# Layer 1 of a four-layer network in one block: projections into the attention's banks, unscaled exponentials turned, reciprocal row sums spread by matmul onto the output

## The chip, the cores and the metric

The kernel is one program on the eight cores of a Trainium2 chip (two dies of four cores). There are four images; two cores work on each, and every core runs the first three layers for its whole image on its own, with no exchange between cores. The metric is device time in microseconds of the slowest core, from one launch. Lower is better. A core's engines are TensorE (PE in the rows, with its weight loads as PEld), VectorE (DVE), ScalarE (ACT), GpSimd (POOL) and SyncE (SP, which only issues transfers here). Each engine runs its own queue in order; they meet by semaphores.

## What is computed

The reference runs four layers on `x` of shape (4, 128, 32, 32): 0, a deformable convolution with a feed-forward part; 1, a global self-attention with a position term; 2, a window attention with a depthwise convolution and a feed-forward part; 3, an attention over patch embeddings with a feed-forward part. The change is in layer 1, and for one small step in layer 0's feed-forward part. With the image as a matrix x of 128 channels by 1024 pixels, layer 1 is, written out by its formulas:

```
q = Wq x + bq        k = Wk x + bk        v = Wv x + bv
pos = rel_h + rel_w                       (128 x 1024)
score[i, j] = sum_c q[c, i] * (k[c, j] + pos[c, j])
prob = softmax over j of score
x = x + gamma * (v prob^T)
```

No scale factor is applied to the scores.

## The kernel before, in words

Channels lie on the 128 partitions, the 1024 pixels (tokens) along the free dimension. Tokens are taken in chunks of 512 (`CH`, two of them, `NCH`) and in tiles of 128 (`TILE`, eight of them, `NT`). To keep float32 precision with the faster fp32r products, a value is split into a high part (rounded to fp32r) and a low part (the difference), and a product is made as three fp32r matmuls, low by high, high by low, high by high (`three_products`, L332 to L337). Matmuls that are written in plain float32 run as two matmul records each; float32 transposes run as one.

A `Phase` is a set of buffers and semaphores; each phase holds one `nc.Block`, and between blocks all engines meet. Ahead of layer 1, `Phase.clear` also clears semaphores.

Layer 0's feed-forward part (`norm_mlp`, tag `l0m`) starts with two VectorE steps, the high part (L467, `l0m_x_high`) and the low part (L453, `l0m_x_low`) of the first half of its input. TensorE waits for both, makes the first of four hidden products (L335 to L337), and then the variance of the second half (`norm.variance`, L247), which also waits for ScalarE's squares. GpSimd has nothing to do in this block.

Layer 1 is two phases, made by `global_layer`.

`global_projections` (tag `l1p`): TensorE makes k, q and v for chunk 0, then for chunk 1 (L1085, L1086, L1088), each into a bank of its own, and then nine matmuls into a bank that nobody reads (`keep_busy`, L319), which only keep the engine busy. VectorE first adds up `pos` (L1111), then k with bias and position (L1116), v with its bias (L1118), and k's low part (L1121). ScalarE adds q's bias (L1097) and makes the high parts (L1099, L1101). GpSimd makes q's low part (L1107).

`global_attention` (tag `l1a`): the loop runs over the eight query tiles n.

- `scores(n)`: TensorE, two key halves of three 512-column products, into one of two pairs of score banks.
- `largest(n)`: VectorE, negated row maximum over 1024 keys (L1208).
- `exp(n)`: ScalarE, exponential with the maximum as bias, row sums accumulated beside it (L1254).
- `inverse(n)`: VectorE, reciprocal of the row sums (L1212).
- `normalize(n)`: the tile is scaled by the reciprocal, the first 512 keys on ScalarE (L1259), the second 512 on VectorE (L1217).
- `flips(n, f)`: TensorE, four transposes of 128 keys each (L1170) for half f, into one of two flip banks.
- `high_part(n, f)`: ScalarE, flip bank to fp32r (L1265). `low_part(n, f)`: VectorE, flip bank less the high part (L1221).
- `values(g, i)`: TensorE, for a group g of two query tiles, four of the eight key tiles, three 256-column products each (L335 to L337 into `l1a_out`).
- `residual(g)`: VectorE, x + gamma times the output of the group (L1226).

The order in each queue is written by hand. TensorE: scores 0 and 1, eight `keep_busy` matmuls, and then for each n: flips(n, 0), scores(n + 2), flips(n, 1), values for the tile pair before. flips(n, f) waits for low_part(n - 1, f), since it uses the same bank. VectorE for each n: inverse(n + 1), low_part(n, 0), normalize(n + 1), largest(n + 2), low_part(n, 1), and residual for every second n from 4. ScalarE for each n: exp(n + 1), high_part(n, 0), normalize(n + 1), high_part(n, 1). The last values are interleaved with the start of layer 2's layer norm: centre (L242), squares (L259), variance (L247), reciprocal (L277), spread over channels (`spreads`, L253), scale (L283). `spreads` is a plain float32 matmul of a broadcast column with the identity, four of them for 512 tokens.

## Time and profile before

| | us |
|---|---|
| median of 3 runs | 646.27 |
| runs | 642.88, 646.32, 646.27 |
| the profiled execution, device time | 647.21 |
| its span on the slowest core (core 4) | 645.6 |
| spans of the eight cores | 637.3 to 645.6 |

On that core TensorE is busy 573.3 us (89% of the span), VectorE 474.3 us (73%), ScalarE 365.0 us (57%), GpSimd 371.9 us (58%). The layers lie one behind the other: layer 0's convolution to about 418 us, its feed-forward part to 438, layer 1 from 439.1 to 490.7, then layers 2 and 3. A layer starts when the one before has ended, so each stretch is read by itself: what is taken from one stretch moves all the later ones by as much. Start times below are microseconds from the span's start, on core 4.

### The profile page before, as it was taken

The numbers are of one execution on the slowest core, as the hardware profiler recorded it, in microseconds if no ns is written. First come the engines' busy times: TensorE is split into PE (matmuls) and PEld (weight loads), VectorE is DVE, ScalarE is ACT, GpSimd is POOL, SyncE is SP. The second block draws the span as 40 slices with busy tenths as digits, with TensorE's granted clock in tenths as the row PEclk, the third lists the DMA queues.
The fourth block names the chain that finished last, engine by engine and source line by source line (L and its number), as shares of the span: only waits on it lengthen the run. The fifth ranks groups of instructions, "written<-read, shape, count | busy, mean of one in ns | idle before, by whom it ended". The sixth has DMA issues, their size and how long they took to land. (4 is left out here: it accounts for less than half of the span.)

```text
span 645.6 us, 15456 instructions; the slowest of 8 cores (637.3 to 645.6 us)
## 1 busy us (share of the span) xinstructions
PE 573.3 (89%) x5640; PEld 514.6 (80%) x5640; DVE 474.3 (73%) x665; ACT 365.0 (57%) x497; POOL 371.9 (58%) x227
## 2 busy tenths in 40 slices
PE   6968979899999999999999999988888658888777
PEld 5537979899999999999999999765665446566566
DVE  1876999899899999889888887765672755362734
ACT  3575565477677557656765674355765524454243
POOL 2119998799999999999999998003002212001210
PEclk9979999899999999999999999999999866999896
DMA  8200000000000000000000000091000000080000
GB/s 233 70 1 1 2 1 3 1 2 1 3 2 2 1 2 2 2 1 3 1 2 3 1 2 2 2 341 50 1 2 17 1 5 5 5 322 3 2 2 17
DMA packets 2521, 17.95 MB, mean 28 GB/s; under 512 B 784, under 2 KB 1168, under 8 KB 1936
## 3 DMA queue, kind: packets, MB, share of 16 engines
q1 hardware_dynamic: 2448, 16.97, 8.1%
q8 instruction: 47, 0.77, 0.5%
q14 instruction: 26, 0.21, 0.1%
HBM read 16.70 MB, written 0.26 MB: 26 GB/s over the span
## 5 line engine op out<-in xcount | busy, mean ns | idle before, releaser
L734 PE MATMUL l_banks<-l_vs,l_wgt_t 128*128 128x88 f32 x2304 | 347.4, 260 | 4.5 <-DVE l_picked L970 4.2
L734 PEld LDWEIGHTS l_banks<-l_vs,l_wgt_t 128*128 128x128 f32 x2304 | 345.0, 192 | 6.3 <-issue 6.2
L875 POOL TENSOR_TENSOR l_wgt<-l_hx,l_hy 128x1024 f32<-128x1024 f32 x144 | 310.0, 2172 | 23.6 <-PE l_banks L716 19.2
L716 PE MATMUL l_banks<-cst,l_wgt 128*128 128x128 f32 x1152 | 312.8, 274 | 2.1 <-POOL l_wgt L875 2.1
L815 ACT ACTIVATE l_wgt_t<-l_banks 128x1024 f32<-128x1024 f32 x144 | 147.4, 1024 | 123.7 <-PE l_banks L734 120.5
L716 PEld LDWEIGHTS l_banks<-cst,l_wgt 128*128 128x128 f32 x1152 | 203.3, 177 | 3.1 <-issue 3.1
L970 DVE TENSOR_TENSOR l_picked<-l_banks,l_pick 128x704 f32<-128x704 f32 x144 | 127.3, 884 | 33.6 <-PE l_banks L734 33.0
L976 DVE TENSOR_REDUCE l_core<-l_picked 128x8 f32<-128x792 f32 x128 | 123.5, 965 | 0.0
L942 DVE TENSOR_TENSOR l_hx<-l_om,cst 128x1152 f32<-128x1152 f32 x32 | 50.0, 1565 | 0.0
L797 ACT ACTIVATE l_hx<-l_hx 128x1152 f32<-128x1152 f32 x32 | 37.1, 1159 | 9.4 <-DVE l_hx L942 9.3
L802 ACT ACTIVATE l_hx<-l_hx 128x1152 f32<-128x1152 f32 x32 | 37.0, 1158 | 0.2
L1470 POOL TENSOR_TENSOR l2a_prob<-l2a_prob,l2a_stat 128x512 f32<-128x512 f32 x8 | 8.3, 1042 | 36.2 <-DVE l2a_stat L1612 36.2
L1107 POOL TENSOR_TENSOR l_q_low<-l1p_q,l_q_high 128x512 fp32r<-128x512 f32 x2 | 2.9, 1450 | 41.0 <-ACT l_q_high L1101 41.0
L858 POOL TENSOR_TENSOR l_hd<-l_om,cst 128x288 f32<-128x288 f32 x16 | 12.5, 781 | 18.3 <-DVE l_om L532 18.3
L1347 POOL MEMSET l_image<- 128x128 f32 (+1 forms) x2 | 0.5, 258 | 38.6 <-POOLq L1148 38.6
L202 ACT ACT_TABLE_LOAD x11 | 14.1, 1283 | 12.9 <-PEq L191 6.2
L1518 PE MATMUL l2a_work<-l2a_turned,bands 128*32 128x32 f32 x768 | 11.8, 230 | 8.8 <-issue 5.7
L1518 PEld LDWEIGHTS l2a_work<-l2a_turned,bands 128*32 128x32 f32 x768 | 10.5, 142 | 10.8 <-issue 10.8
L1803 POOL MEMSET l3f_raw<- 128x128 f32 x1 | 0.2, 205 | 32.0 <-SPq L1745 32.0
L867 POOL TENSOR_TENSOR l_hy<-l_hd,l_om 128x288 f32<-128x288 f32 x16 | 13.7, 859 | 7.5 <-ACT l_om L551 7.5
L947 DVE TENSOR_TENSOR l_pick<-l_strip,cst 128x792 f32<-128x792 f32 x16 | 17.3, 1080 | 0.0
L259 ACT ACT_TABLE_LOAD x4 | 5.1, 1283 | 19.7 <-DMA vecs<-in_vecs 8.5
(404 smaller groups left out, 805.0 us busy)
## 6 DMA issues: line engine op xcount, KB each, us to landing
bands<-in_bands SPq DMA_DIRECT2D x1, 6144.0 KB, 21.9
conv<-in_conv SPq DMA_DIRECT2D x1, 4096.0 KB, 19.1
late<-in_late SPq DMA_DIRECT2D x1, 2496.0 KB, 15.9
conv<-in_conv SPq DMA_DIRECT2D x1, 1024.0 KB, 6.2
cst<-in_cst SPq DMA_DIRECT2D x1, 876.5 KB, 9.8
x<-in_x SPq DMA_DIRECT2D x2, 256.0 KB, 4.7
early<-in_early SPq DMA_DIRECT2D x1, 344.0 KB, 6.0
rows<-in_rows SPq DMA_DIRECT2D x1, 344.0 KB, 7.8
```

The costliest lines, as they stand in the source:

```text
L202: act.activation(self.sb(f"table_{func.name}", [P, 1])[:, :], of, func)
L716: last = pe.transpose(flip[n % 2][:, p, :], wgt[:, n % 3, p].rearrange("t r x -> t (r x)"), const(cst, "ident"))
L734: last = pe.matmul(val[n % 2][:, p, 0:SC], wgt_t[:, n % 2, p, :], vs[:, g].rearrange("p c k -> p (c k)"), start=True, stop=True)
L797: act.activation(d, d, ACT.Abs).then_inc(abs_ready, 1)
L802: act.activation(d, d, ACT.Relu, scale=-1.0, bias=1.0).then_inc(hx_ready, 1)
L815: act.activation(wgt_t[:, n % 2], flip[n % 2], ACT.Copy).then_inc(evacuated, 1)
L875: pool.tensor_tensor(wgt[:, n % 3], hx[:, i % 2, u * UP:(u + 1) * UP, :].unsqueeze(2).broadcast_to([P, UP, STRIP, W]), hy[:, i % 2, u * UP ...
L942: dve.tensor_tensor(hx[:, i % 2, at:at + PP], points(om, i, 0, at, PP).unsqueeze(2).broadcast_to([P, PP, W]), const(cst, "iota_x").unsquee ...
L947: dve.tensor_tensor(pick[:, i % 2], points(located.strip, i, 0).unsqueeze(2).broadcast_to([P, HPT, NS]), const(cst, "iota_s").unsqueeze(1) ...
L970: dve.tensor_tensor(picked[:, u * UP:(u + 1) * UP], val[s][:, :, 0:SC].rearrange("p m (c k) -> p m c k", k=NS), pick[:, i % 2, u * UP:(u + ...
L976: dve.tensor_reduce(core[:, i // 2, at:at + GC], picked[:, g * PT:(g + 1) * PT].rearrange("p n c k -> p c n k"), AX.XY, ALU.add).then_inc( ...
L1518: last = pe.matmul(work[i * QUADRANT:(i + 1) * QUADRANT, n // HALF, n % HALF * W:(n % HALF + 1) * W], taps[:, n, a, i, :], turned[:, n * J ...
```

## The change

`global_projections` and `global_attention` become one phase `l1` with one block.

- The projections of k and q land in the two halves of the score banks, those of v in the two output banks. Scores of tile 0 wait for k's and q's low parts chunk by chunk, and overwrite them. The `keep_busy` matmuls go from nine and eight to six, behind scores(1).
- q with its bias is not stored: ScalarE writes the high part straight from the bank with the bias added, and VectorE makes the low part from the bank (`low_query`); GpSimd's subtraction is gone.
- `pos` is added up by GpSimd in layer 0's feed-forward block, by `aside`, and no longer by VectorE at the start of layer 1.
- Both `normalize` steps are gone. `flips` wait for the exponentials alone; `rsum` keeps the reciprocal sums of all eight tiles.
- Behind the last values of each group, two plain float32 matmuls of a broadcast `rsum` column with the identity put the reciprocals, one per token, along the free dimension into the other half of the group's output bank. ScalarE copies them to SBUF (`take_share`), and `residual` becomes two VectorE steps: output times gamma times share, and the sum with x.
- ScalarE's order is now high_part(n, 0), exp(n + 1), high_part(n, 1), with exp(1) ahead of the loop; the centre of the next norm waits for the second VectorE step of group 1.

The diff, without the parts that only move (signature, `aside` passed through, semaphore names, the copies of `value`, `high_query` and `high_key`):

```diff
+def positions(pool, pos, rel):
+
+    pool.tensor_tensor(pos[:, :].rearrange("c (h w) -> c h w", w=W), rel[:, 0:H].unsqueeze(2).broadcast_to([P, H, W]),
+                       rel[:, H:H + W].unsqueeze(1).broadcast_to([P, H, W]), ALU.add)
...
-        banks = ph.ps("banks", [P, NCH, 3, CH])
-        idle = ph.ps("idle", [P, CH])
...
-            @block.tensor
-            def _(pe):
-                for n in range(NCH):
-                    c = chunk(x, n)
-                    pe.matmul(banks[:, n, 0, :], weight(mats, "L1_WkT"), c, start=True, stop=True).then_inc(k_ready, 1)
-                    pe.matmul(banks[:, n, 1, :], weight(mats, "L1_WqT"), c, start=True, stop=True).then_inc(q_ready, 1)
-                    for i in range(per):
-                        last = pe.matmul(banks[:, n, 2, i * C:(i + 1) * C], c[:, i * TILE:(i + 1) * TILE], weight(mats, "L1_WvT"), start=True, stop=True)
-                    last.then_inc(v_ready, 1)
...
-                    pool.wait_ge(q_high, n + 1)
-                    pool.tensor_tensor(chunk(qs[1], n), q[:, n, :], chunk(qs[0], n), ALU.subtract).then_inc(q_low, 1)
...
+        qs, ks = ([ph.sb(f"{name}_{part}", [P, T], F32R) for part in ("high", "low")] for name in ("q", "k"))
+        k, v = ph.sb("k", [P, NCH, CH]), ph.sb("v", [P, NT, C])
...
+        rsum = ph.sb("rsum", [P, NT])
+        share, shared = ph.sb("share", [P, 2, GS]), ph.sb("shared", [P, 2, GS])
...
+        k_ps, q_ps, v_ps = [score[:, n, 0:CH] for n in range(NCH)], [score[:, n, CH:2 * CH] for n in range(NCH)], [out[:, n, :] for n in range(NCH)]
...
-                def scores(n):
+                def projections(n):
+                    pe.matmul(k_ps[n], weight(mats, "L1_WkT"), chunk(x, n), start=True, stop=True).then_inc(k_ready, 1)
+                    pe.matmul(q_ps[n], weight(mats, "L1_WqT"), chunk(x, n), start=True, stop=True).then_inc(q_ready, 1)
+
+                def value_projections(n):
+                    for i in range(per):
+                        last = pe.matmul(v_ps[n][:, i * C:(i + 1) * C], chunk(x, n)[:, i * TILE:(i + 1) * TILE], weight(mats, "L1_WvT"), start=True, stop=True)
+                    last.then_inc(v_ready, 1)
+
+                def scores(n, halves):
                     if n >= 2:
                         pe.wait_ge(exp_ready, n - 1)
-                    for h in range(HW // CH):
+                    for h in halves:
+                        if n == 0:
+                            pe.wait_ge(k_low, h + 1)
+                            pe.wait_ge(q_low, h + 1)
                         last = three_products(pe, score[:, n % 2, h * CH:(h + 1) * CH], [t[:, n * TILE:(n + 1) * TILE] for t in qs],
                                               [t[:, h * CH:(h + 1) * CH] for t in ks], True, True)
-                    last.then_inc(score_ready, 1)
+                    if h == 1:
+                        last.then_inc(score_ready, 1)
 
                 def flips(n, f):
-                    pe.wait_ge(prob_ready[f], n + 1)
+                    pe.wait_ge(exp_ready, n + 1)
                     if n:
                         pe.wait_ge(low, 2 * (n - 1) + f + 1)
                     for m in range(KT):
                     if i == 0:
                         pe.wait_ge(low, 2 * GT * (g + 1))
                         pe.wait_ge(v_low, 1)
-                        if g >= 2:
+                        if g < 2:
+                            pe.wait_ge(v_done, NCH)
+                        else:
                             pe.wait_ge(out_read, g - 1)
...
+                        pe.wait_ge(rsum_ready, GT * (g + 1))
+                        for j in range(GT):
+                            last = pe.matmul(out[:, g % 2, GS + j * TILE:GS + (j + 1) * TILE], rsum[:, GT * g + j:GT * g + j + 1].broadcast_to([P, P]), const(cst, "ident"),
+                                             start=True, stop=True)
                         last.then_inc(out_ready, 1)
 
-                scores(0)
-                scores(1)
-                keep_busy(pe, out[:, 0, :], idle_w, 8)
+                projections(0)
+                projections(1)
+                value_projections(0)
+                scores(0, [0])
+                value_projections(1)
+                scores(0, [1])
+                scores(1, [0, 1])
+                keep_busy(pe, flip[:, 1].rearrange("p k t -> p (k t)"), idle_w, 6)
                 for n in range(NT):
                     flips(n, 0)
                     if n + 2 < NT:
-                        scores(n + 2)
+                        scores(n + 2, [0, 1])
                     flips(n, 1)
                     if n == NT - 1:
                         pe.wait_ge(exp_ready, NT - 1)
-                        pe.wait_ge(out_read, NG // 2)
+                        pe.wait_ge(added, NG // 2)
                         nextnorm.centre(pe, 0)
...
+                def key(n):
+                    dve.wait_ge(k_ready, n + 1)
+                    dve.scalar_tensor_tensor(k[:, n, :], k_ps[n], column(vecs, "L1_bk"), chunk(pos, n), ALU.add, ALU.add).then_inc(k_done, 1)
+
+                def low_key(n):
+                    dve.wait_ge(k_high, n + 1)
+                    dve.tensor_tensor(chunk(ks[1], n), k[:, n, :], chunk(ks[0], n), ALU.subtract).then_inc(k_low, 1)
+
+                def low_query(n):
+                    dve.wait_ge(q_high, n + 1)
+                    dve.scalar_tensor_tensor(chunk(qs[1], n), q_ps[n], column(vecs, "L1_bq"), chunk(qs[0], n), ALU.add, ALU.subtract).then_inc(q_low, 1)
+
...
-                    dve.reciprocal(stat[:, n % 2, 2:3], stat[:, n % 2, 1:2]).then_inc(rsum_ready, 1)
-
-                def normalize(n):
-                    c = prob[:, n % 2, HW // 2:]
-                    dve.wait_ge(rsum_ready, n + 1)
-                    dve.tensor_scalar(c, c, stat[:, n % 2, 2:3], None, ALU.mult).then_inc(second_ready, 1)
+                    dve.reciprocal(rsum[:, n:n + 1], stat[:, n % 2, 1:2]).then_inc(rsum_ready, 1)
 
...
-                    dve.wait_ge(out_ready, g + 1)
-                    dve.scalar_tensor_tensor(c, out[:, g % 2, 0:GS], column(vecs, "L1_gamma"), c, ALU.mult, ALU.add).then_inc(out_read, 1)
-
+                    c, s = x[:, g * GS:(g + 1) * GS], shared[:, g % 2, :]
+                    dve.wait_ge(share_ready, g + 1)
+                    dve.scalar_tensor_tensor(s, out[:, g % 2, 0:GS], column(vecs, "L1_gamma"), share[:, g % 2, :], ALU.mult, ALU.mult).then_inc(out_read, 1)
+                    dve.wait_ge(out_read, g + 1)
+                    dve.tensor_tensor(c, c, s, ALU.add).then_inc(added, 1)
+
+                key(0)
+                low_query(0)
+                low_key(0)
+                key(1)
+                low_query(1)
+                low_key(1)
+                value(0)
+                value(1)
                 largest(0)
                 largest(1)
                 inverse(0)
-                normalize(0)
                 for n in range(NT):
...
+                ph.table(act, ACT.Exp, const(cst, "ident", 0, 1))
...
+                        act.wait_ge(rsum_ready, n - 1)
                     act.activation(prob[:, n % 2, :], score[:, n % 2, :], ACT.Exp, bias=stat[:, n % 2, 0:1], accum_out=stat[:, n % 2, 1:2]).then_inc(exp_ready, 1)
-
-                def normalize(n):
-                    c = prob[:, n % 2, 0:HW // 2]
-                    act.wait_ge(rsum_ready, n + 1)
-                    act.activation(c, c, ACT.Copy, scale=stat[:, n % 2, 2:3]).then_inc(first_ready, 1)
...
+                def take_share(g):
+                    act.wait_ge(out_ready, g + 1)
+                    if g >= 2:
+                        act.wait_ge(out_read, g - 1)
+                    act.activation(share[:, g % 2, :], out[:, g % 2, GS:2 * GS], ACT.Copy).then_inc(share_ready, 1)
+
+                for n in range(NCH):
+                    high_query(n)
+                    high_key(n)
+                act.wait_ge(v_done, NCH)
                 act.activation(vbs[0][:, :, :], v[:, :, :], ACT.Copy).then_inc(v_high, 1)
                 exp(0)
-                normalize(0)
+                exp(1)
                 for n in range(NT):
-                    if n + 1 < NT:
+                    high_part(n, 0)
+                    if n + 1 < NT and n:
                         exp(n + 1)
-                    high_part(n, 0)
-                    if n + 1 < NT:
-                        normalize(n + 1)
                     high_part(n, 1)
+                    if n % GT == 0 and n >= 2 * GT:
+                        take_share(n // GT - 2)
                 ph.table(act, ACT.Sqrt, const(cst, "ident", 0, 1))
                 nextnorm.square(act, 0)
                 nextnorm.gains(act, 0)
...
                 nextnorm.root(act, 0)
-
-
+                take_share(NG - 2)
+                take_share(NG - 1)
...
+            pos = sb(mid, "pos", [P, HW])
...
-            norm_mlp(nc, "l0m", next0, split.tiles[0], "L0_mlp_b1", split.tiles[1], "L0_mlp_b2", vecs, cst, (split.low, split.count), None, (fetched, bands_loaded))
+            norm_mlp(nc, "l0m", next0, split.tiles[0], "L0_mlp_b1", split.tiles[1], "L0_mlp_b2", vecs, cst, (split.low, split.count), None, (fetched, bands_loaded), lambda pool: positions(pool, pos, rel))
             Phase.clear(nc)
-            global_layer(nc, x, split.tiles[0][0], rel, late, vecs, rows, cst, sb, next1)
+            global_layer(nc, "l1", split.tiles[0][0], x, pos, late, vecs, rows, cst, next1)
```

## Rows read from the trace of the kernel before

**Rows 1.** The page: its head, and the TensorE clock granted in 40 equal slices.
```profile
span 645.6 us, 15456 instructions; the slowest of 8 cores (637.3 to 645.6 us)
...
PEclk9979999899999999999999999999999866999896
```

**Rows 2.** Timeline, TensorE, marks in layer 1: start, duration, engine, line, operation, [idle before].
```profile
452.92 0.63 PE L1170 MATMUL l1a_flip<-cst,l1a_prob 128*128 128x128 f32 x4 [0.69 <-ACT l1a_prob L1259]
...
459.46 0.63 PE L1170 MATMUL l1a_flip<-cst,l1a_prob 128*128 128x128 f32 x4 [1.41 <-DVE l1a_prob_t_low L1221]
...
476.40 0.63 PE L1170 MATMUL l1a_flip<-cst,l1a_prob 128*128 128x128 f32 x4 [0.26 <-DVE l1a_prob_t_low L1221]
...
488.38 0.36 PE L335 MATMUL l1a_out<-l1a_prob_t_high,l1a_v_low 128*128 128x256 f32 x1
...
490.97 1.10 PE L242 MATMUL l2q_banks<-x,cst 128*128 128x512 f32 x2 [0.91 <-PEq L1148]
```

**Rows 3.** Timeline, TensorE, one turn of the loop (n = 3).
```profile
463.62 0.63 PE L1170 MATMUL l1a_flip<-cst,l1a_prob 128*128 128x128 f32 x4
464.00 0.48 PE L335 MATMUL l1a_score<-l_k_high,l_q_low 128*128 128x512 f32 x1
...
465.24 0.39 PE L337 MATMUL l1a_score<-l_k_high,l_q_high 128*128 128x512 f32 x1
...
466.13 0.36 PE L335 MATMUL l1a_out<-l1a_prob_t_high,l1a_v_low 128*128 128x256 f32 x1
...
467.53 0.28 PE L337 MATMUL l1a_out<-l1a_prob_t_high,l1a_v_high 128*128 128x256 f32 x1
467.79 0.63 PE L1170 MATMUL l1a_flip<-cst,l1a_prob 128*128 128x128 f32 x4
```

**Rows 4.** Timeline, ScalarE, loop: a high part, and the next exponential.
```profile
462.09 0.59 ACT L1265 ACTIVATE l1a_prob_t_high<-l1a_flip 128x512 fp32r<-128x512 f32 x1
...
465.15 1.12 ACT L1254 ACTIVATE l1a_prob<-l1a_score,l1a_stat 128x1024 f32<-128x1024 f32 x1 [1.37 <-DVE l1a_stat L1208]
```

**Rows 5.** Timeline, VectorE, loop: low part, normalize, largest.
```profile
462.79 0.69 DVE L1221 TENSOR_TENSOR l1a_prob_t_low<-l1a_flip,l1a_prob_t_high 128x512 fp32r<-128x512 f32 x1 [0.32 <-ACT l1a_prob_t_high L1265]
463.39 0.48 DVE L1217 TENSOR_SCALAR l1a_prob<-l1a_prob,l1a_stat 128x512 f32<-128x512 f32 x1
463.79 1.22 DVE L1208 TENSOR_REDUCE l1a_stat<-l1a_score 128x1 f32<-128x1024 f32 x1
```

**Rows 6.** Groups of instructions of layer 1: count, then busy us, mean ns, idle before.
```profile
L1107 POOL TENSOR_TENSOR l_q_low<-l1p_q,l_q_high 128x512 fp32r<-128x512 f32 x2 | 2.9, 1450 | 41.0 <-ACT l_q_high L1101 41.0
L1226 DVE SCALAR_TENSOR_TENSOR x<-l1a_out,vecs,x 128x256 f32<-128x256 f32 x4 | 1.9, 481 | 0.7 <-PE l1a_out L337 0.7
L1254 ACT ACTIVATION_READ_ACCUMULATOR l1a_prob<-l1a_score,l1a_stat 128x1 f32 x8 | 1.5, 192 | 0.0
L1116 DVE SCALAR_TENSOR_TENSOR l1p_k<-l1p_banks,vecs,l1p_pos 128x512 f32<-128x512 f32 x2 | 1.5, 748 | 0.2 <-DVE l1p_pos L1111 0.2
L253 PE MATMUL l1a_score<-cst,l1a_next_rstd 128*128 128x128 f32 x8 | 1.1, 274 | 0.0
```

**Rows 7.** Timeline, VectorE: steps beside GpSimd's, in layers 0 and 3.
```profile
63.71 3.02 DVE L942 TENSOR_TENSOR l_hx<-l_om,cst 128x1152 f32<-128x1152 f32 x1
...
83.86 1.38 DVE L942 TENSOR_TENSOR l_hx<-l_om,cst 128x1152 f32<-128x1152 f32 x1
...
584.56 0.85 DVE L1813 SCALAR_TENSOR_TENSOR l_share<-x,side,l_share 128x512 f32<-128x512 f32 x1
```

**Rows 8.** Timeline, GpSimd: its steps at the same times.
```profile
61.36 4.15 POOL L875 TENSOR_TENSOR l_wgt<-l_hx,l_hy 128x1024 f32<-128x1024 f32 x2
...
583.63 2.61 POOL L1806 COPY l3f_pixels<-x 128x64 f32<-128x64 f32 x8
```

**Rows 9.** Timeline, VectorE and TensorE: start of layer 0's feed-forward part.
```profile
418.06 0.49 DVE L467 TENSOR_SCALAR l0m_x_high<-ahead,vecs 128x512 fp32r<-128x512 f32 x1 [0.33 <-PEq L656]
...
421.27 1.05 PE L247 MATMUL l0m_banks<-cst,l0m_squares 128*128 128x32 f32 x8 [0.79 <-ACT l0m_squares L259]
```

81 lines of the change are left out of this document (26 added, 55 removed).

## The prediction

> **What bounds the kernel now.** I read the page first: a span of 645.6 us on the slowest core, and a TensorE clock of nine tenths or more in every slice that touches layer 1 [rows 1]. So no half-speed matmuls are to be won there, but they could be lost. Layer 1 ends in a meeting of all engines and what follows waits for it, so a microsecond taken inside comes off the end. The timeline of TensorE then gives five marks [rows 2]: the first transposes at 452.92, the first turn of the loop that also has values to multiply at 459.46, the first turn without scores at 476.40, the last four key tiles' values at 488.38, and layer 2's first matmul at 490.97. Layer 1 begins at 439.1. I work each stretch out for itself.
>
> In the loop a turn takes 467.79 - 463.62 = 4.17 us [rows 3]. Is that TensorE's own work? Its pieces are transposes 464.00 - 463.62 = 0.38, scores 465.24 + 0.23 - 464.00 = 1.47, transposes again 0.38, values 467.53 + 0.12 - 466.13 = 1.52, in all 3.75. So TensorE waits 0.42 a turn. The ring that takes 4.17 runs through ScalarE and VectorE [rows 4, 5]: exponential with its sum 1.1, high part 0.6 and a hand-over of 0.1, low part 0.6, normalize 0.4, largest 1.22 and a hand-over of 0.13 to the next exponential, which ScalarE reaches 1.37 too early. Sum 4.15. VectorE's normalize stands inside this ring, ScalarE's stands beside it.
>
> **Start, up to the first transposes.** Before, q's low part on GpSimd (1.45 us) is the last thing ahead of the meeting [rows 6], then come six products, two maxima, exponential, reciprocal and normalize up to 452.92 [rows 2]. After, VectorE runs k, q's low part and k's low part for both chunks, then v twice. k's projection ends at 440.2, so it starts at 440.35 (0.17 earlier than now, as `pos` is ready). Six steps of 0.68 to 0.75 and two of 0.69, overlapping by 0.1 where one follows directly, with 0.9 of waiting for ScalarE's high parts, end at 446.7. I price `low_query` by the k row, same form, 0.75 [rows 6]. Scores of tile 0 are through at 446.6, so they hide behind v. largest(0) takes 1.22 [rows 5], the exponential 1.1 and its sum 0.19 [rows 4, 6]; with three hand-overs of 0.1 the first transposes come at 449.3. **Gain 3.6.** GpSimd's low part of v starts at about 448, ends by 450.4 (2.4 us, twice a q step less its start) and is wanted at 457: hidden.
>
> **The first two turns.** No values yet, so the ring decides: high, low, largest, exponential. By the same durations the third turn's transposes come at 455.5. That is 6.15 after the first ones, 6.54 now [rows 2]. **Gain 0.4.** The new order puts exp(n + 1) behind high_part(n, 0); in turn 0 exp(1) is already done.
>
> **The four full turns.** Without normalize the ring is: transposes 0.63 and 0.1, high 0.5, exponential and sum 1.2, reciprocal 0.3, low 0.7, 0.15 back to TensorE, 3.5 in all. TensorE's 3.75 is now the longer, so TensorE sets the pace. Its addition: two plain float32 matmuls per group. Four such take 8 records at about 0.1 apart, so two take 0.4 [rows 6]; bounds 0.2 (one record each) and 0.55 (not overlapped at all). Turns are 3.75 and 4.15 in alternation, four of them 15.8, against 476.40 - 459.46 = 16.94 [rows 2]. **Gain 1.1.** take_share in ScalarE's queue delays the exponential behind it, and the second residual step delays VectorE's reciprocal; both have over 0.2 us of room in a turn that TensorE paces.
>
> **The last two turns.** There TensorE waits for low parts behind largest(7), and the centre waits for the residual. From the first turn without scores to the last values now: 488.38 - 476.40 = 11.98 [rows 2]. After, with two normalizes less in the ring twice, but with the two residual steps ahead of the centre (one 0.48 [rows 6], one about 0.42) and 0.4 of spreading: 10.9. **Gain 1.1.** Behind the waiting centre TensorE queues all remaining values; this is in the 10.9. The table load for the square root hides behind values(2, 1), as squares are ready about when these end.
>
> **The tail.** From the last values to layer 2: 490.97 - 488.38 = 2.6 [rows 2]. After come two spreading matmuls with latency 0.55, ScalarE's 128x256 copy with a hand-over 0.45, and the second VectorE step with its wait 0.5, one behind the other. The copy is not in the trace: bounds 0.19 (the sum's read, rows 6) and 0.59 (twice the size, rows 4), taken 0.35. The sum step has the size of the residual, 0.48 at most [rows 6], taken 0.42, not under 0.2. **Loss 1.4** (bounds 0.9 to 1.8).
>
> Layer 1 in all: 3.6 + 0.4 + 1.1 + 1.1 - 1.4 = **4.8 gained**.
>
> **The moved `pos`.** It looks free: GpSimd is idle in layer 0's feed-forward part. But a step that VectorE starts while GpSimd works can be held until GpSimd is done. L942 started at 63.71, while GpSimd worked from 61.36 to 65.51, and ended at 66.73: 3.02 us, where the same step took 1.38 at another time [rows 7, 8]. Once GpSimd had finished it needed 1.2. At 584.56 GpSimd was inside a run of copies and VectorE's step took 0.85 for some 0.75 [rows 6 to 8]. In the new block GpSimd and VectorE are released together, and VectorE's first step, the high part at 418.06, has what it needs at once [rows 9]. I take GpSimd to be first, since it starts without any wait and releases the others. `pos` then takes about 2.0 us (half of the merged row, 4.15 for two steps of this size [rows 8]), and the high part ends 1.8 later. Behind it wait the low part and TensorE's first product; behind that stands the variance, which had 0.79 of idle ahead of it, waiting for ScalarE [rows 9]. So 1.8 - 0.8 = **1.0 lost**, which the rest of the block passes on. Bounds 0 (VectorE first) and 1.5 (2.4 us for `pos`).
>
> The Trainium skill (SBUF — State Buffer, section "Who interferes with whom") states the same as a rule: whichever of GpSimd and a VectorE step with two SBUF inputs, or in a two-port mode, starts first keeps the shared port pair for its whole length. By that rule the loss is either all of it or none, depending on who starts first. The 3.02 against 1.38 above agrees with it.
>
> **Sum.** 4.8 - 1.0 = 3.8. Against the profiled execution's own time, 647.2 - 3.8 = 643.4. That execution was 0.9 above the median of the three runs, so against the median it is **642.4**, and that is my number.
>
> **Rivals.**
> 1. *The loop does not get faster*: the ring is still the longer, because a reciprocal waits for an exponential that now stands behind a high part. For it: VectorE's low_part(n, 0) still stands behind the reciprocal of the next tile. Against: 3.5 against 3.75 above. Then the 1.1 of the full turns and the 1.1 of the last ones stay away: 642.4 + 2.2 = 644.6.
> 2. *VectorE is first, `pos` costs nothing*: 641.4. For it: one meeting releases both, and no row shows who starts first.
> 3. *Slower than before*: TensorE's granted clock falls. The change drops eleven of seventeen filler matmuls, and the 1.8 us wait of `pos` and the waits of the first two turns are new idle time. The granted clock was full in layer 1, yet in the slices from about 516 us, with a loosely filled TensorE, it reads 6 [rows 1], a mix of 2.4 and 1.2 GHz. At 1.2 GHz each matmul takes up to twice as long; with TensorE working about eight tenths of the time, a stretch of 10 us at that level costs up to 8: 650.4. It decides from a stretch of about 5 us, where the 3.8 are gone. Against: the idle gaps of 1.41 us in the loop now did not lower it [rows 2], and after the change the start is fuller than before.
> 4. *The change isn't what it says for ScalarE*: a second table load in the merged block, or a barrier saved that wasn't on the path; 1.3 to 1.5 of the start stays away: 643.8.
>
> **How the numbers follow.** Forecast 0.50, rival 1 0.17, rival 2 0.15, rival 3 0.10, rival 4 0.08. About 0.5% (3.2 us, that is 643.0) is what a measurement of this kernel can tell from no change, and the forecast lies just beyond it. The cores' spans differ by 8 us [rows 1] and the three runs by 3.4, with the stretches behind layer 1 at changing clock; so each case has about 1.5 to either side. Faster by over 0.5%: 0.7 of the forecast, 0.9 of rival 2, 0.15 of rival 1 and some of rival 4, 0.54. Slower by over 0.5% (above 649.5): most of rival 3, 0.07. Between: 0.39. The range goes from 639.2 (rival 2, cheap bounds, a lucky clock) to 646.4 (rival 1 with dear bounds); rival 3 is left outside.
>
> **What would show it.** First transposes 10.2 us after layer 1's first matmul, not 13.8. Turns of 3.75 and 4.15 in alternation with TensorE without idle time; if they stay at 4.1 or more with waits for low parts, it is rival 1. A VectorE high part L467 of about 2.2 instead of 0.49 in layer 0's feed-forward part; at 0.49 it is rival 2. A clock digit under 9 between the slices of 420 and 490 us would be rival 3. Layer 1 from 51.9 us (439.1 to 490.97) to 47.0. Wrong would be above all a layer 1 that shrinks as said while the total doesn't: then layers 2 and 3 gave it back by their clock.

## The result, and the profile after

| | before | after |
|---|---|---|
| runs | 10 | 10 |
| median, us | 647.98 | 641.23 |
| profiled execution, us (span) | 647.2 (645.6) | 638.53 (637.0) |
| ratio of the times, 95% interval | | 0.9897 [0.9865, 0.9928] |

The change makes the kernel 1.0% faster (0.7 to 1.35%), some 6.7 us. The forecast was 642.4, that is 3.9 under the median shown of before, with a range up to 646.4; 646.27 x 0.9897 gives 639.6, close to its lower end. So the direction and the range held, and the gain was 1.7 times the one worked out; a third of it came from a stage that the forecast put at nothing, so that the total still fell inside the range, 0.4 above its lower end, was luck. Medians of all runs contain executions in which the cores of one die ran at a lower clock; the ratios leave these out, and so do the means over cores below (cores whose mean granted clock is under 0.945).

The page of the changed kernel, head and granted clock, beside [rows 1]:

```profile
span 637.0 us, 15452 instructions; the slowest of 8 cores (632.6 to 637.0 us)
...
PEclk9789999999999999999999999999999988999897
```

Where the 6.5 us between the two profiles went, as means over the eight cores (a stage runs from its first matmul to that of the next):

| stage | before | after | difference | forecast |
|---|---|---|---|---|
| layer 0, feed-forward | 21.05 | 21.86 | +0.81 | +1.0 |
| layer 1 | 51.86 | 47.45 | -4.41 | -4.8 |
| layer 2, attention with its projections | 70.38 | 68.12 | **-2.26** | 0 |
| layer 2, feed-forward | 21.17 | 21.16 | -0.01 | 0 |
| layer 3, attention | 43.10 | 43.18 | +0.08 | 0 |
| layer 3, feed-forward to the end | 17.52 | 16.93 | -0.59 | 0 |
| all ahead of these | 416.18 | 416.05 | -0.13 | 0 |

The first two rows are the change, -3.6 where -3.8 was forecast. The third is code that the change does not touch. The last one varies from 15.6 to 19.3 between cores and kernels with the clock there, and I read nothing into it.

Timeline of TensorE after, marks in layer 1 (start, duration, engine, line, operation, [idle before]), beside [rows 2, 3]. Layer 1's first matmul is at 439.87.

```profile
450.22 0.63 PE L1142 MATMUL l_flip<-cst,l_prob 128*128 128x128 f32 x4
...
456.32 0.63 PE L1142 MATMUL l_flip<-cst,l_prob 128*128 128x128 f32 x4 [1.00 <-DVE l_prob_t_low L1216]
...
460.03 0.60 PE L1142 MATMUL l_flip<-cst,l_prob 128*128 128x128 f32 x4
461.86 0.60 PE L1142 MATMUL l_flip<-cst,l_prob 128*128 128x128 f32 x4
463.72 0.60 PE L1159 MATMUL l_out<-cst,l_rsum 128*128 128x128 f32 x4
464.16 0.60 PE L1142 MATMUL l_flip<-cst,l_prob 128*128 128x128 f32 x4
...
471.98 0.60 PE L1142 MATMUL l_flip<-cst,l_prob 128*128 128x128 f32 x4
...
483.20 0.36 PE L335 MATMUL l_out<-l_prob_t_high,l_v_low 128*128 128x256 f32 x1
...
484.71 0.60 PE L1159 MATMUL l_out<-cst,l_rsum 128*128 128x128 f32 x4
487.29 1.10 PE L242 MATMUL l2q_banks<-x,cst 128*128 128x512 f32 x2 [1.97 <-PEq L1107]
```

The first transposes come 10.35 after the first matmul (13.81 before). The turns are 3.71 and 4.13 in alternation, and the two spreading matmuls of L1159 take 464.16 - 463.72 = 0.44. No idle time stands before the transposes at 460.03 and 464.16: TensorE sets the pace. From the last values to layer 2 it is now 487.29 - 483.20 = 4.09.

The groups that the change adds or alters, layer 1 after (count | busy us, mean ns of one | idle before), beside [rows 6]:

```profile
L1221 DVE SCALAR_TENSOR_TENSOR l_shared<-l_out,vecs,l_share 128x256 f32<-128x256 f32 x4 | 1.9, 478 | 1.9 <-ACT l_share L1279 1.9
L1223 DVE TENSOR_TENSOR x<-x,l_shared 128x256 f32<-128x256 f32 x4 | 1.7, 425 | 0.4
L1279 ACT ACTIVATE l_share<-l_out 128x256 f32<-128x256 f32 x4 | 1.5, 385 | 3.8 <-PE l_out L1159 3.8
L1199 DVE SCALAR_TENSOR_TENSOR l_q_low<-l_score,vecs,l_q_high 128x512 fp32r<-128x512 f32 x2 | 1.5, 746 | 0.9 <-ACT l_q_high L1256 0.9
```

The sum step was taken as 0.42 and is 0.425; the copy was taken as 0.35 and is 0.385; `low_query` as 0.75 and is 0.746.

The start of layer 0's feed-forward part, VectorE and then GpSimd, beside [rows 9]:

```profile
418.15 2.17 DVE L472 TENSOR_SCALAR l0m_x_high<-ahead,vecs 128x512 fp32r<-128x512 f32 x1 [0.33 <-PEq L661]
420.42 0.75 DVE L458 SCALAR_TENSOR_TENSOR l0m_x_low<-ahead,vecs,l0m_x_high 128x512 fp32r<-128x512 f32 x1
```

```profile
418.13 1.91 POOL L1067 TENSOR_TENSOR pos<-rel 128x1024 f32<-128x1024 f32 x1 [14.86 <-POOLq L661]
```

GpSimd starts 0.02 us ahead, and the high part, which takes 0.49 alone, ends at 420.32, 0.28 after GpSimd. TensorE's first product then has 1.61 of idle time ahead of it, waiting for the low part. The Trainium skill (SBUF — State Buffer, section "Who interferes with whom") says that who starts first keeps the shared ports to its end; the row agrees, with a lead of 0.02 us.

Now the attention of layer 2, which nobody touched. The band matmuls' group on the page, of before and of after:

```profile
L1518 PE MATMUL l2a_work<-l2a_turned,bands 128*32 128x32 f32 x768 | 11.8, 230 | 8.8 <-issue 5.7 <-DVE l2a_turned L1616 3.1
```

```profile
L1536 PE MATMUL l2a_work<-l2a_turned,bands 128*32 128x32 f32 x768 | 10.2, 214 | 7.4 <-issue 4.8
```

"Issue" is idle time in which TensorE waits for nothing that the profile shows. Before, on core 4, one such stop splits the first run of band matmuls (timeline of TensorE), although all that they read is there:

```profile
518.14 1.57 PE L1518 MATMUL l2a_work<-l2a_turned,bands 128*32 128x32 f32 x99 [3.06 <-DVE l2a_turned L1616]
521.42 1.50 PE L1518 MATMUL l2a_work<-l2a_turned,bands 128*32 128x32 f32 x93 [1.71 <-issue]
```

The trace also has the transfers of instructions. In the page of after:

```profile
q8 instruction: 47, 0.77, 0.5%
```

These are 47 packets of 16 KB. TensorE's records (5640 weight loads, as many matmuls, and its semaphore and other control instructions) are 12,148 before, so one packet goes with 258 of them, and the packets follow TensorE's progress. In layer 2 before, on the six cores on which the attention took 70.5 to 71.4 us, the first packet after 20 us started 27.4 to 28.1 us after the layer's first matmul, that is when the run had begun; on the two others, and on all cores after the change, at 20.8 to 25.2, and there the attention took 67.6 to 68.8. One more packet starts inside the run or its wait, at 28.1 to 30.4, also where the first one came early, and no stop of this length goes with it: what the slow cores lack is the packet before it. So theory A: the change moved TensorE's instructions by some places in their stream (18 records more by the first band matmul), and this moved that packet from inside the run to ahead of the wait before it. Its rivals: the clock in layer 2 (theory B), and the other engines' new streams (theory C).

### The profile page after: what moved, and what is told of

Same layout as the page of the kernel before. It is cut to its first block and busy times, and to the rows that moved or that the text cites. A ratio compares the mean times of both kernels' runs of the same rounds, so it can differ in the third digit from the quotient of the medians.

```text
span 637.0 us, 15452 instructions; the slowest of 8 cores (632.6 to 637.0 us)
## 1 busy us (share of the span) xinstructions
PE 562.4 (88%) x5645; PEld 507.1 (80%) x5645; DVE 479.1 (75%) x662; ACT 359.1 (56%) x490; POOL 371.5 (58%) x226
## 5 line engine op out<-in xcount | busy, mean ns | idle before, releaser
L1111 POOL TENSOR_TENSOR l_v_low<-l_v,l_v_high 128x1024 fp32r<-128x1024 f32 x1 | 2.4, 2393 | 28.7 <-ACT l_v_high L1285 28.7
L1536 PE MATMUL l2a_work<-l2a_turned,bands 128*32 128x32 f32 x768 | 10.2, 214 | 7.4 <-issue 4.8
L1536 PEld LDWEIGHTS l2a_work<-l2a_turned,bands 128*32 128x32 f32 x768 | 9.0, 126 | 9.2 <-issue 9.2
```

What stands on the lines that cost most here:

```text
L1536: last = pe.matmul(work[i * QUADRANT:(i + 1) * QUADRANT, n // HALF, n % HALF * W:(n % HALF + 1) * W], taps[:, n, a, i, :], turned[:, n * J ...
```

## The experiments

All edits are against the kernel after the change unless "before" is said.

**1. The place of the instructions, alone.** Against the kernel before:

```diff
                 keep_busy(pe, out[:, 0, :], idle_w, 8)
+                for _ in range(18):
+                    pe.wait_ge(score_ready, 2)
```

> The kernel before, with 18 more waits on TensorE behind layer 1's fillers, each on something that has already happened, so that every later instruction of TensorE stands 18 places further on, as it does in the changed kernel. No work is changed; the waits lie where TensorE is idle, so layer 1 stays at 51.9 us. Theory A (the attention of layer 2 gained 2.3 us because the fetches of TensorE's instructions fall elsewhere relative to the band matmuls): layer 2's attention takes 68.1 instead of 70.4, and the stop of about 2 us in the band matmuls at 28 us after layer 2's start is gone. Theory B (TensorE's clock in layer 2, set by the time at which layer 2 starts or by the activity ahead of it): 70.4 as before. Theory C (layer 1's new form on other engines changes their instruction streams, and these compete for the same fetches): 70.4 as before too.

Layer 2's attention took 68.29 on the mean of the cores (67.0 to 69.2) where it took 70.38 before; layer 1 stayed at 51.86. The packet started at 20.8 to 21.4 on all eight cores. On core 4, whose layer 2 begins at the same 491.0 in both kernels, the transfers between 496 and 518.9 (packets, MB, share), of before and of this kernel, and the timeline of this kernel:

```profile
q14 instruction: 1, 0.01, 0.1%
```

```profile
q8 instruction: 1, 0.02, 0.3%
q14 instruction: 1, 0.01, 0.1%
```

```profile
518.03 2.79 PE L1520 MATMUL l2a_work<-l2a_turned,bands 128*32 128x32 f32 x192 [2.77 <-DVE l2a_turned L1618]
520.76 0.85 PE L1530 MATMUL l2a_flip<-cst,l2a_prob 128*128 128x128 f32 x4
```

All 192 band matmuls run through in 2.79 us; before they needed 1.57 + 1.71 + 1.50 = 4.78. No work and no other engine's instructions were changed, so the place of TensorE's instructions is enough to take the stop away, and C is not needed for it. The stop is no clock effect either, since no matmul runs in its 1.71 us; but the clock is not wholly apart from the stage's time (experiment 3 and the account below). The mean of the eight spans in this profile is 641.20, against 641.28 in that of before: what layer 2 gained was lost ahead of layer 0's feed-forward part (417.40 against 416.18) and in the last stage (18.10 against 17.52), which differ so between profiles and chips. So the gain had to be timed.

**2. The same kernel, timed.**

> The kernel before with the 18 satisfied waits on TensorE again, now timed. If the place of TensorE's instruction fetches is what gave layer 2's attention 2.1 us, this kernel, which does the very work of the kernel before, is 1 to 2.5 us faster than it (0.15 to 0.4%); six of eight cores gained 2 to 3 us in the first look, and the slowest core decides. If that look was chance, the two are equal within 0.5 us.

Ratio 0.995 [0.9902, 0.9997]. The mean over undisturbed cores is finer (per run, runs with at least three such cores): 638.87 with a standard error of 0.22 (13 runs) against 640.99 with 0.20 (21 runs of before on the same chip), 2.1 us less. Eighteen instructions that do nothing made the kernel before faster. In the profile layer 2's attention took 68.18, with the packet at 20.8 to 20.9 on all eight cores.

**3. The place taken back.** The six fillers of layer 1 (L1170) and the three at the end of layer 0's feed-forward part go, 18 instructions fewer:

```diff
-                keep_busy(pe, flip[:, 1].rearrange("p k t -> p (k t)"), idle_w, 6)
...
-                if result is None:
+                if result is None and tag != "l0m":
                     keep_busy(pe, banks[:, 2, :], w1[0], 3)
```

> The changed kernel, without layer 1's six filler matmuls and without the three at the end of layer 0's feed-forward part: 18 instructions of TensorE fewer, so that its stream stands where it did before the change when layer 2 begins. Theory A (place in TensorE's stream): layer 2's attention goes back from 68.1 to 70.4 us with a stop of 2 us at about 28. Theories B and C: it stays at 68.1. This also asks the rival of the prediction on the clock: if fillers are what holds the granted clock in layer 1, the start and the first turns run at the lower clock now and layer 1 grows from 47.4 by 2 us or more; if not, it stays at 47.4 within 0.2.

Seven cores kept their packet at 22.0 to 25.3 and took 68.4 to 69.4; one had it at 27.9 and took 71.8, with a stop of 1.99 us. So the stop can come back, but the expectation of 70.4 on all cores missed. The other runs say the same. Up to the first band matmul TensorE has 8948 records before and in this kernel, and 8966 in the changed one; experiments 6 and 8 have 8930 and experiment 7 has 8942, fewer than before, and the packet was early on all their 24 cores; experiment 9 has the 8966 of the changed kernel, and it was late (27.4 to 27.7) on four of eight cores, which took 69.3 to 70.5. So the count of records does not say when the packet comes, and that the change's own 18 records removed the stop is not shown. What holds on all kernels is that the stage is long where the packet is late: in the two-block kernel on 12 of 16 cores without the 18 waits and on none of 16 with them, in the merged block on 5 of 76 undisturbed ones. The merged block also has one block's jumps fewer, which no record shows, so equal counts need not be equal places (not tested), and cores that differ under one and the same kernel show that timing has a part as well. On the clock: layer 1's first transposes came at 10.35 on six cores, and at 11.74 and 11.93 on two. There the granted clock fell. Windows of core 2 (start:end, length, busy and count by engine, then the clock):

```profile
439.00:443.00 4.00, 3.44 (x5) 1.60 (x6) 0.75 (x1) 1.49 (x2) 0.00 (x0) 0.58 0.00 0
443.00:447.00 4.00, 4.00 (x23) 2.93 (x21) 3.03 (x5) 2.53 (x4) 0.00 (x0) 1.00 0.02 4
```

0.58 is a stretch mostly at 1.2 GHz. It cost 1.4 to 1.6 us, on two of eight cores. It begins 0.6 and 0.2 us before layer 1's first matmul, and so ahead of the place of the six fillers: it can come from the three missing at the end of the part before, and not from the six. Nothing here shows that layer 1's six fillers hold the clock.

**4. `pos` alone**, in the kernel before, moved to GpSimd as the change has it:

```diff
-                dve.tensor_tensor(pos[:, :].rearrange("c (h w) -> c h w", w=W), rel[:, 0:H].unsqueeze(2).broadcast_to([P, H, W]),
-                                  rel[:, H:H + W].unsqueeze(1).broadcast_to([P, H, W]), ALU.add).then_inc(pos_ready, 1)
-                dve.wait_ge(pos_ready, 1)
...
+            @block.gpsimd
+            def _(pool):
+                if aside is not None:
+                    aside(pool)
```

> The kernel before, with `pos` alone moved to GpSimd in layer 0's feed-forward part. By my theory that part grows from 21.05 to 21.7 us and layer 1's first transposes come 0.1 to 0.2 earlier after its first matmul (13.6 to 13.7 instead of 13.81); layer 1 otherwise stays at 51.7 to 51.9. The attention of layer 2 (70.4 us before, 68.1 with the whole change): if its gain came with layer 1's new form or with the place of TensorE's instructions in their stream, it stays at 70.4 here, since TensorE's instructions are the same; if it comes from the time at which layer 2 starts, a shift of 0.5 could move it by some tenths at most.

The feed-forward part took 21.72 on four cores, as expected, and 22.6 to 23.2 on the four others. The packet in layer 2 came at 27.2 to 28.1 on six cores, which took 69.9 to 71.4, and early on two, which took 67.8 and 68.3: as in the kernel before. The instructions of TensorE are those of before and the start of layer 2 has moved by 1.3 us on the mean, so theory A's expectation of 70.4 held at 70.07. The first transposes of layer 1 stayed at 13.82 after its first matmul: that VectorE no longer computes `pos` there brought nothing, since GpSimd's low part of the queries ends the projections in either case. On five cores layer 1 took 0.75 longer, by a stretch at the lower clock in its last turns.

**5. `pos` out of VectorE's way:**

```diff
             def _(pool):
                 if aside is not None:
+                    pool.wait_ge(x_low, 1)
                     aside(pool)
```

> The changed kernel, with GpSimd's step for `pos` held until VectorE's first low part of the feed-forward block is written. If the 0.67 us that layer 0's feed-forward part lost come from `pos` holding VectorE's first step: that step is back at 0.5 us (2.17 with the change), the low part's wait of TensorE is gone, and the part takes 21.05 on the mean of the cores instead of 21.72. If the loss has another source (where the block's tiles lie, the new engine in the block's meeting), it stays at 21.7. If a later VectorE step of the same block meets `pos` in its new place, part of the loss comes back there.

The part took 21.06 on every core. Core 3, VectorE and GpSimd:

```profile
417.49 0.49 DVE L473 TENSOR_SCALAR l0m_x_high<-ahead,vecs 128x512 fp32r<-128x512 f32 x1 [0.33 <-PEq L662]
418.08 0.75 DVE L459 SCALAR_TENSOR_TENSOR l0m_x_low<-ahead,vecs,l0m_x_high 128x512 fp32r<-128x512 f32 x1
```

```profile
418.98 1.91 POOL L1068 TENSOR_TENSOR pos<-rel 128x1024 f32<-128x1024 f32 x1 [16.37 <-DVE l0m_x_low L459]
```

And the second half of the loss showed itself. Of the nine kernels with the contended `pos`, 38 of 72 cores needed 22.6 to 23.2 for this part and the others 21.7; of the five without it (before, experiments 1, 2, 5 and 12) none of 40 did. Windows of the changed kernel, core 1 (22.83) and then core 2 (21.73), four microseconds from the wait's end on:

```profile
419.27:423.27 4.00, 4.00 (x21) 3.69 (x20) 0.21 (x2) 2.81 (x5) 0.00 (x0) 0.63 1.06 381
```

```profile
422.15:426.15 4.00, 4.00 (x26) 3.17 (x24) 1.22 (x4) 2.95 (x6) 0.00 (x0) 1.00 1.16 393
```

After TensorE has waited for the held step, the clock was granted at 1.2 GHz on one of them (0.63 as a mean) and at 2.4 on the other. Each such stretch goes with 0.9 to 1.45 us on top of the 0.67. In this kernel layer 2's attention took 69.39, not 68.12: five cores had a stretch at the low clock at its very start and took 69.1 to 70.3, the three without it 68.5 to 69.2. So the 0.8 saved did not show in this one profile, whose spans have a mean of 635.56 where the changed kernel's have 634.75.

**6. What the shares cost.** Shares left out, so the output is not divided by the sums:

```diff
-                        pe.wait_ge(rsum_ready, GT * (g + 1))
-                        for j in range(GT):
-                            last = pe.matmul(out[:, g % 2, GS + j * TILE:GS + (j + 1) * TILE], rsum[:, GT * g + j:GT * g + j + 1].broadcast_to([P, P]), const(cst, "ident"),
-                                             start=True, stop=True)
...
-                        take_share(n // GT - 2)
```

> The changed kernel with the shares left out: no spreading matmuls, no copy of them on ScalarE, and the residual in one VectorE step as before the change; the attention's output is then not divided by the sums. It prices what the unscaled exponentials cost. By the prediction's terms: the two full turns that end a group fall from 4.13 to 3.7 us (0.42 each), the last two turns from 11.2 to about 10.6, and the tail from 4.09 back to 2.6. Layer 1: 47.45 - 0.85 - 0.6 - 1.5 = 44.5. If VectorE's or ScalarE's ring hides behind those matmuls, the 4.13 turns fall by less than 0.3 and layer 1 stays above 44.8.

Turns 3.72, 3.69, 3.69, 3.69, the last two turns 10.84 (11.21 with shares), the tail 2.58, layer 1 44.68. The terms are priced right: 0.44 twice, 0.37, 1.51, in all 2.8 us that the new form of normalizing costs.

**7. Which engine sets the pace.** Scores of tiles 2 to 7 with two of their three products:

```diff
-                        last = three_products(pe, score[:, n % 2, h * CH:(h + 1) * CH], [t[:, n * TILE:(n + 1) * TILE] for t in qs],
-                                              [t[:, h * CH:(h + 1) * CH] for t in ks], True, True)
+                        for w, c in ((qs[1], ks[0]), (qs[0], ks[1]), (qs[0], ks[0]))[1 if n >= 2 else 0:]:
+                            last = pe.matmul(score[:, n % 2, h * CH:(h + 1) * CH], w[:, n * TILE:(n + 1) * TILE], c[:, h * CH:(h + 1) * CH],
+                                             start=c is ks[1] if n >= 2 else w is qs[1], stop=w is qs[0] and c is ks[0])
```

> The changed kernel, where the scores of tiles 2 to 7 leave out one of their three products (the low part of the queries), so that TensorE has about 0.49 us less to do in each turn. It asks what sets the pace of the loop now. The prediction said TensorE by 3.75 against a ring of 3.5 through ScalarE and VectorE. If TensorE alone sets the pace and the ring is shorter than 3.25, the plain turns fall from 3.71 to 3.22 and those with spreading from 4.13 to 3.64. If the ring is 3.5 as priced, the plain turns stop at 3.5 and the others at 3.65. If the ring already sets it (rival 1), all turns stay at 3.7 and 4.1.

Turns 3.63, 3.89, 3.48, 4.07, in all 15.07 where the change has 15.66. Neither expectation: a plain turn does fall, to 3.48, the ring that the prediction priced at 3.5, and TensorE now waits (0.17 and 1.10 for low parts). The turn in which VectorE also has both residual steps and ScalarE the copy stays at 4.07:

```profile
466.62 0.63 PE L1143 MATMUL l_flip<-cst,l_prob 128*128 128x128 f32 x4
...
468.34 0.63 PE L1143 MATMUL l_flip<-cst,l_prob 128*128 128x128 f32 x4 [0.17 <-DVE l_prob_t_low L1217]
470.24 0.61 PE L1160 MATMUL l_out<-cst,l_rsum 128*128 128x128 f32 x4
```

The first turn with spreading falls further, from 4.13 to 3.89. So TensorE sets the pace, but 0.49 us less of its work brings only 0.15 a turn. The loop has reached its other bound too.

**8. The merged block alone.** The loop normalizes as before, in the merged block:

```diff
+                def normalize(n):
+                    c = prob[:, n % 2, HW // 2:]
+                    dve.wait_ge(rsum_ready, n + 1)
+                    dve.tensor_scalar(c, c, rsum[:, n:n + 1], None, ALU.mult).then_inc(second_ready, 1)
```

> The changed kernel with the loop as it was before: both halves of the exponentials divided by their sum on ScalarE and VectorE ahead of the transposes, in the order of before, one residual step, no spreading. What is left of the change is the merged block and the moved `pos`. Expected: first transposes 11.1 us after layer 1's first matmul (10.35 with the change, 13.81 before: normalizing the first tile costs 0.75 again), first two turns 6.5, four full turns 16.9, last two 12.0, tail 2.6, so layer 1 at 49.1. Then 2.7 of the 4.4 us are the merged block's and 1.7 come from not normalizing. If layer 1 is over 50, the start's gain hangs on the unscaled exponentials; if under 48.5, the loop's change brought next to nothing.

First transposes at 11.43, turns 4.22 (4.16 before), tail 2.59, layer 1 49.81, 0.7 more than the 49.1 expected. So the merged block is worth 51.86 - 49.81 = 2.05 and the unscaled exponentials 49.81 - 47.45 = 2.36, of which 1.08 at the start. Layer 2's attention took 67.67 on the mean, and 66.4 to 67.7 on seven cores (71.6 on the eighth, with the packet at 24.5 and 27 us of the stage at the lower clock, the most of all cores): its gain has nothing to do with how layer 1 normalizes.

**9. The last group's spreading moved ahead of its values**, into the bank of the last scores:

```diff
                 nextnorm.variance(pe, 0)
+                spread(NG - 1, score[:, 1, 0:GS]).then_inc(spread_ready, 1)
                 values(NG - 1, 0)
```

> The changed kernel, with the last group's spreading matmuls moved ahead of its values, into the score bank that the last exponential left free, so that ScalarE's copy of them runs beside the values. Expected: the tail falls from 4.09 to about 3.15 us (both spreading matmuls with their latency, the copy of 0.38 and its hand-over go; the second VectorE step stays), the last values start at most 0.1 later since TensorE waits in that stretch anyway, and layer 1 goes from 47.45 to 46.5. If the two matmuls only move ahead and push the values back by their 0.44, it is 46.95.

The tail fell to 3.18, but the last values came 0.46 later, layer 1 46.99: the matmuls had only moved. Here the late packet was back on four cores (see experiment 3), and layer 2's attention took 68.76.

**10. Fillers behind the last values:**

```diff
                 values(NG - 1, 1)
+                keep_busy(pe, flip[:, 1].rearrange("p k t -> p (k t)"), idle_w, 6)
```

> The changed kernel with six filler matmuls behind layer 1's last values, in the 4.1 us in which TensorE has nothing to do. Two earlier kernels had a stretch at the lower clock from layer 2's first matmul on, on four or five of eight cores; the changed kernel had none in its one profile. If that tail of idle time is what lowers the clock there, no core has one here. Layer 1 stays at 47.45 and the time is that of the changed kernel, or up to 0.5 us less where its runs had such stretches; if the fillers delay the meeting, layer 1 grows.

On the undisturbed cores layer 1 took 47.45, and none had the low clock at layer 2's start. The ratio is 0.9944 [0.9895, 0.9994]; by undisturbed cores 635.80 (standard error 0.25), near the changed kernel's 635.65 (0.34), whose runs are others than these; the kernel before itself has means from 639.1 to 641.0 on three chips. No gain of its own can be told.

**11. Eighteen waits more in the changed kernel too:**

> The changed kernel with 18 more satisfied waits on TensorE in layer 1's start. Of the changed kernel the 16 KB fetch ahead of the band matmuls started anywhere from 20.8 to 25.2 us after layer 2's first matmul. By the fetch theory it moves to 20.8 to 21.5 on all cores and layer 2's attention stays at 68.1 or falls a little (67.5 to 68.3); by the clock theory nothing moves but with the clock's stretches. Layer 1 stays at 47.45.

The packet came at 20.8 to 22.1 (21.5 at the latest was expected), but layer 2's attention took 68.72, above the 67.5 to 68.3 expected: nothing more is to be had there. And here the waits were not free: the first transposes came at 11.13 instead of 10.35, and layer 1 took 47.92 instead of 47.45. That the changed start leaves TensorE less idle time is the likely reason.

**12. All together**: `pos` behind the low part, the last spreading ahead of the first centre (where TensorE waits anyway), six fillers at the end.

```diff
+                    pool.wait_ge(x_low, 1)
                     aside(pool)
...
                     if n == NT - 1:
+                        spread(NG - 1, score[:, 1, 0:GS]).then_inc(spread_ready, 1)
                         pe.wait_ge(exp_ready, NT - 1)
```

> The changed kernel with three edits at once: `pos` behind the first low part, the last group's spreading matmuls ahead of the first centre in the bank that the last exponential left, and six fillers at layer 1's end. Expected: layer 0's feed-forward part 21.05 instead of 21.72 with no stretch at the lower clock, the tail 3.18, the last values at most 0.2 later (the centre waits 0.29 for the residual anyway), so layer 1 at 46.6 to 46.7, and no low clock at layer 2's start. In all 1.5 us less than the changed kernel: a ratio to the kernel before of about 0.987. If layer 2's attention gets its fetches late again (27 us instead of 21 to 25), 2 us of that go.

Core 3, TensorE:

```profile
475.66 1.23 PE L1143 MATMUL l_flip<-cst,l_prob 128*128 128x128 f32 x8 [0.62 <-DVE l_prob_t_low L1224]
476.73 0.61 PE L1149 MATMUL l_score<-cst,l_rsum 128*128 128x128 f32 x4
477.18 1.10 PE L242 MATMUL l_score<-x,cst 128*128 128x512 f32 x2
...
484.64 1.55 PE L319 MATMUL l_flip<-L_mlp_w_high 128*128 128x512 f32 x6
486.48 1.10 PE L242 MATMUL l2q_banks<-x,cst 128*128 128x512 f32 x2 [0.30 <-PEq L1108]
```

The centre follows the spreading without the idle 0.29 that it had. The feed-forward part took 21.06 on all cores, layer 1 46.73 (tail 3.36: the fillers now end last and hold the meeting for 0.2), layer 2's attention 67.25 to 68.5 on the undisturbed cores with the packet at 20.8 to 21.5. The ratio to before is 0.9893 [0.9835, 0.9951]; by undisturbed cores 634.08 (0.27, 6 runs) against 640.99 of before on the same chip and 635.80 of experiment 10's kernel, the change with fillers alone: 1.7 us better than that. Against the change itself the ratios to before tell nothing (0.9893 and 0.9897). On cores 4 and 5 of this profile, whose clock was low through layer 1 and layer 2, layer 1 took 50.99.

## Why the prediction was right, and where it was short

*Start, 3.6 gained*: 13.81 - 10.35 = 3.46. Right. *First two turns, 0.4*: 6.54 - 6.12 = 0.42. Right. *Four full turns, 1.1*: 16.94 - 15.66 = 1.28, turns of 3.71 and 4.13 for 3.75 and 4.15. Right in size and in cause: TensorE sets the pace, and experiment 7 bears out that rival 1 was put aside. But "both have over 0.2 us of room" was too generous as a statement on the copy and the second residual step: with TensorE relieved, the first turn that has them falls by 0.24, but the second stops at 4.07 against 4.13, so its room is 0.06. Experiment 8 splits the start's 3.46: 2.38 are the merged block's, with GpSimd's subtraction gone, and 1.08 come from not normalizing.

*Last two turns, 1.1*: 11.98 - 11.21 = 0.77. Short by 0.3. I gave two normalizes back in full; experiment 6 shows that with no shares at all the stretch is still 10.84.

*Tail, 1.4 lost*: 4.09 - 2.59 = 1.50, and 1.51 by experiment 6. Right; the copy was 0.035 and the hand-overs some 0.07 dearer.

*`pos`, 1.0 lost*: GpSimd did come first, by 0.02 us, and held the step for 1.68 (1.8 said). The slack before the variance was some 1.0 rather than 0.8, so the fixed loss is 0.67. Rival 2 (VectorE first) is out: on all 72 cores of the nine kernels with this `pos` the high part took 2.17 or more. What the step missed is what TensorE's longer wait does to its clock: 38 of 72 cores got a stretch at 1.2 GHz for another 0.9 to 1.45. Rival 4 is out as well: the start gained in full, with one table load. On the mean the clock makes the move of `pos` dearer, not cheaper, than 1.0: in experiment 4 it is 22.34 - 21.05 = 1.3. In the profile of the change only one core had it, so 0.81.

*Rival 3, the clock falls, 650.4*: not as said. In layer 1 of the changed kernel the clock was full on every core; with nine fillers gone, three of them just ahead of layer 1, it fell on two of eight (experiment 3). But its mechanism lives, at 0.9 to 1.45 us and not the 8 of the rival, in the part before.

**What failed is what the sum left out.** The prediction let layers 2 and 3 stand as they were and warned only that their clock might take the gain back. In fact layer 2's attention gave 2.26 us more, a third of the result, as the stop in its band matmuls was gone from six cores of eight. Over all kernels here, on undisturbed cores: with the packet at 27.2 us or later (17 cores) this stage took 69.3 to 71.8, mean 70.7; with it at 20.8 to 25.9 (91 cores) 66.3 to 70.3 but for one, mean 68.4. The clock plays beside it: among the early ones, the ten with a low stretch at the layer's start took 69.7 on the mean, the others 68.2. And the late cores had 19.5 us of the stage at the lower clock, the early ones 14.4. A straight-line fit over these 108 cores puts 1.6 us to the late packet and 0.14 to each microsecond at the lower clock, an estimate; whether the stop itself brings some of the lower clock is not shown. The stop itself could be seen in the trace of before ("issue" of 5.7 us in L1518), but not that this change would remove it.

*Open*: what in the change made the packet early. It is not the count of records (experiments 3, 6, 7, 8 and 9). The place in the stream through jumps that no record shows, and the time at which TensorE reaches it, both remain. That the loss of 2 us goes with the late packet, and that 18 waits take it away without any other change, is shown by experiments 1 and 2; the rule by which a fetch starts is not.

## What to carry to other kernels

A change of one engine's instructions can move time in a later stage that it does not touch, through where its instruction packets come: when a result is off by more than its own stages show, compare every stage's length in both traces, look at the idle time put down to "issue" and at the instruction transfers, and try the old kernel with a few idle instructions added before crediting the change. Work moved to an idle GpSimd should wait until VectorE's first steps of the block are through; one wait gave 0.67 us back on every core and up to 1.45 more where the clock had fallen. And once TensorE sets the pace, price the ring behind it as well: here 0.49 us less work brought 0.15.

## What the runs showed of the hardware that I had not expected

- TensorE's instructions come in 16 KB packets, one per some 258 records, and in a run of short matmuls (192 in 2.79 us) where the packet starts 27.2 us or more into the layer instead of 20.8 to 25.9, it stops for 1.4 to 2.5 us (1.71 on core 4 of the kernel before). The Trainium skill (Runtime: NRT & Kernel Launch, section "Instruction fetch mechanics") gives blocks of 16 KiB or 256 instructions, which agrees, and calls the cost of crossing one mostly hidden; in this run it is not.
- Eighteen satisfied waits made a kernel 2.1 us faster (638.87 against 640.99), and put the changed kernel's first transposes 0.8 later and its layer 1 at 0.47 more.
- After a wait of 1.61 us of TensorE the clock was granted at 1.2 GHz on 38 of 72 cores, and not on the others, with the same kernels; on none of 40 without that wait.
- GpSimd led VectorE by 0.018 to 0.020 us on all 72 cores, and each time VectorE's step took 2.17 us instead of 0.49. No run has VectorE ahead.
